# Moving a one-hot tile to ScalarE and turning the scores earlier in a graph attention stage

**Profile.** One profiled execution on the slowest core, in us unless ns is written; L12 is line 12 of the kernel. 1 busy time (PEld: TensorE's weight loads), 2 busy tenths in 40 slices (PEclk: granted clock), 3 DMA queues, 4 the chain that ended last, 5 costly groups with the idle time before them and its releaser, 6 DMA issues. The chain is left out here.

```text
span 2655.2 us, 38924 instructions
## 1 busy us (share of the span) xinstructions
PE 1815.6 (68%) x8961; PEld 1217.6 (46%) x8961; DVE 1941.0 (73%) x3898; ACT 1354.2 (51%) x4961; POOL 1004.3 (38%) x1064
## 2 busy tenths in 40 slices
PE   4991677777777644327999137677777777667998
PEld 1440455555555432214666014455555555444655
DVE  5658899999999848517453778798888988660591
ACT  1230388888887854412222112477778877724222
POOL 1330766666666500030000410767666666202000
PEclk9895799999999978558999569898889888877899
DMA  2110877777777801113221113777777777410001
GB/s 75 43 52 27 250 217 214 224 224 221 214 218 220 182 26 36 64 67 122 99 99 58 52 49 109 235 213 204 208 204 204 208 205 200 77 38 0 25 10 39
DMA packets 153532, 347.17 MB, mean 131 GB/s; under 512 B 32005, under 2 KB 64326, under 8 KB 152710
## 3 DMA queue, kind: packets, MB, share of 16 engines
q0 software_dynamic: 72800, 237.30, 31.1%
q1 hardware_dynamic: 80549, 107.76, 13.3%
HBM read 315.79 MB, written 29.17 MB: 130 GB/s over the span
## 5 line engine op out<-in xcount | busy, mean ns | idle before, releaser
L963 POOL DMA_INDIRECT L_att_ring<-kv_table,other_node x880 | 863.8, 982 | 597.4 <-issue 236.4
L1240 ACT ACTIVATE L_att_ring<-L_att_ring 128x64 f32<-128x64 f32 (+1 forms) x3520 | 805.8, 319 | 0.0
L1318 PE MATMUL L_att_pA<-L_att_ring,L_att_oh 128*128 128x260 f32 (+1 forms) x1760 | 521.6, 445 | 269.9 <-ACT L_att_ring L1240 94.0
L1318 PEld LDWEIGHTS L_att_pA<-L_att_ring,L_att_oh 128*128 128x128 f32 x1760 | 363.6, 219 | 392.9 <-issue 333.4
L1280 PE MATMUL L_att_pQ<-q_place,L_att_ohT 128*128 x2640 | 381.1, 291 | 46.9 <-issue 27.3
L1280 PEld LDWEIGHTS L_att_pQ<-q_place,L_att_ohT 128*128 128x128 bf16 x2640 | 253.2, 103 | 150.5 <-issue 95.1
L1031 DVE TENSOR_TENSOR L_att_ring<-L_att_pQ,L_att_ring 128x1024 f32<-128x1024 f32 x220 | 266.7, 1212 | 14.2 <-DMA L_att_ring<-kv_table,other_node 10.0
L1040 DVE TENSOR_REDUCE L_att_s<-L_att_ring 128x16 f32<-128x1024 f32 (+1 forms) x220 | 265.7, 1208 | 0.5
L1138 DVE TENSOR_TENSOR sums<-L_att_pA,sums 128x260 f32 (+1 forms) x440 | 185.0, 420 | 74.2 <-PE L_att_pA L1318 60.7
L1209 ACT ACTIVATE L_att_ring<-L_att_diff 128x64 f32<-128x64 f32 (+5 forms) x74 | 22.1, 321 | 320.3 <-DVE L_att_diff L1094 320.3
L1894 POOL DMA_INDIRECT combine_y<-expert_out,place x25 | 40.3, 1611 | 306.5 <-PEq L1886 296.1
(11 more groups left out here) (385 smaller groups left out, 2758.3 us busy)
## 6 DMA issues: line engine op xcount, KB each, us to landing
L_att_rows<-low_of_edge SPq DMA_DIRECT2D x112, 256.0 KB
experts_w<-in_L_ffn_w SPq DMA_DIRECT2D x16, 1024.0 KB
L_att_rows<-type_of_edge SPq DMA_DIRECT2D x56, 256.0 KB
L_att_ring<-kv_table,other_node POOLq DMA_INDIRECT x880
kv_table<-L_qkv SPq DMA_DIRECT2D x52, 256.0 KB, 2.0
L_att_starts<-segment_starts SPq DMA_DIRECT2D x336, 4.0 KB
expert_in<-gate_zeros SPq DMA_DIRECT2D x4, 1024.0 KB
experts_x<-expert_in SPq DMA_DIRECT2D x8, 512.0 KB
```

Source lines behind the costliest of these rows:

```text
L963: nc.gpsimd.indirect_dma_start(out=ring[:, sl % RING, 0:2 * D], out_offset=None, in_=dram.kv, in_offset=bass.IndirectOffsetOnAxis(ap=c.oth ...
L1240: last = nc.scalar.activation(v, v, ACT.Copy, scale=ring[:, i, 2 * D + h:2 * D + h + 1])
L1318: last = nc.tensor.matmul(pA[gp % 2][:, :], oh[j][:, i, :], ring[:, gq % RQ * QUAD + i, D:2 * D + H], start=i % 2 == 0, stop=i % 2 == 1)
```

**Timings so far.**

- time, median of three: 2650.21 us
- profiled execution: 2656.94 us, span 2655.2 us
- mean granted TensorE clock: 0.864
- busy, whole span: TensorE 68%, VectorE 73%, ScalarE 51%, GpSimd 38%
- 240 to 860 us (layer 0 attention): VectorE 570.11 us, ScalarE 454.73, TensorE 436.38, GpSimd 388.37; DMA share 0.73
- 1640 to 2220 us (layer 1 attention): VectorE 509.35 us, ScalarE 420.94, TensorE 412.00, GpSimd 398.21; DMA share 0.71

**Computes.**

```python
# layer 0: 4 heads of 64, keys moved by the edge's relation
mod_k = K[src] + 0.2 * rel[:, None, :]
scores = jnp.einsum('ehd,ehd->eh', Q[dst], mod_k) / D ** 0.5
seg_max = jax.ops.segment_max(scores, dst, num_segments=N)
ex = jnp.exp(scores - seg_max[dst])
denom = jax.ops.segment_sum(ex, dst, num_segments=N)
agg = jax.ops.segment_sum((ex / denom[dst])[:, :, None] * V[src], dst, num_segments=N)
# layer 1: 8 heads of 32, no relation, otherwise the same
```

**Modification.** ScalarE also forms the one-hot tile of quad 0, so that VectorE forms only that of quad 2. ScalarE forms those of quads 0 and 1 ahead of the chunk's exponents, and the flags of the next chunk, which came after the exponents, now come ahead of them too. TensorE turns the scores of a chunk right behind the next chunk's first queries, ahead of the sums of quads 1 and 2. In layer 0 one comparison over both tables replaces two. The last two parts and the first act through code that both layers share; the two tables exist in layer 0 only.

```diff
--- before.py
+++ after.py
@@ -869,7 +869,7 @@
     RQ = RING // QUAD
     TABLES = 2 if layer == 0 else 1
     SCALAR_WEIGHTS = (0, 1, 2, 3) if layer == 0 else (1, 3)
-    SCALAR_ONEHOTS = (1, 3)
+    SCALAR_ONEHOTS = (0, 1, 3)
     with ExitStack() as ctx:
         def sb(name, shape, dt):
             return ctx.enter_context(nc.sbuf_tensor(T + name, shape, dt))
@@ -1000,10 +1000,8 @@
                     dve.wait_ge(rows_in[u], (hh // 2 + 1) * 16 * TABLES)
                     if hh >= 2:
                         dve.wait_ge(q_ready, min((hh - 1) * HALF // 2, PAIRS))
-                    for k in range(TABLES):
-                        ins = nc.vector.tensor_scalar(ohT[u][:, k, :], rows[u][:, k, :], c.lane[:, 0:1], None,
-                                                      ALU.is_equal)
-                    ins.then_inc(ohT_made, 1)
+                    nc.vector.tensor_scalar(ohT[u][:, :, :], rows[u][:, :, :], c.lane[:, 0:1], None,
+                                            ALU.is_equal).then_inc(ohT_made, 1)
 
                 def keys_of(gq):
                     return ring[:, place(gq), 0:D]
@@ -1168,7 +1166,6 @@
                     if p < CHUNKS:
                         make_ohT(2 * p + 2)
                     relations(p, 2)
-                    onehot(e, 0)
                     accumulate(e - 1, 3, 0)
                     weight(e, 0)
                     product(p, 2)
@@ -1244,10 +1241,13 @@
                 aways = Steps(act, oh_away)
                 spread_flags(0)
                 for k in range(CHUNKS):
+                    onehot(k, 0)
+                    onehot(k, 1)
+                    spread_flags(k + 1)
                     exponents(k)
-                    spread_flags(k + 1)
                     for j in range(CQ):
-                        onehot(k, j)
+                        if j > 1:
+                            onehot(k, j)
                         weight(k, j)
 
             @block.tensor
@@ -1324,9 +1324,9 @@
                 for p in range(CHUNKS + 2):
                     e = p - 1
                     q_of_edges(p, 0)
+                    turn_scores(e)
                     sums(e - 1, 1)
                     sums(e - 1, 2)
-                    turn_scores(e)
                     q_of_edges(p, 1)
                     turn_maxima(e)
                     sums(e - 1, 3)
```

**Estimate beforehand.** VectorE was taken to set the pace of both attention stages, with GpSimd's gathers a near limit in the second. Savings of 42 and 38 us gave 2650 - 42 - 38 = 2570 us; predicted 2572 us, range 2545 to 2612.

**Outcome.** The edit saved 2.4% of the run time.

The kernel after takes 2587.28 us (median of four, 2585.13 to 2588.40) against 2648.90 us for the kernel before beside it: a ratio of 0.9764, 95% interval 0.9738 to 0.9789, 61.6 us saved. The forecast was 2572 us, between 2545 and 2612.

A forecast was written before the change was run, and what follows sets the result against it.

The forecast's parts named there:

- VectorE's tile: Both attention layers: one of VectorE's two one-hot tiles goes to ScalarE, freeing 0.68 us a chunk on VectorE.
- The scan's wait: First layer: VectorE's running maximum waits for turned scores, 25.6 us over 25 chunks; turning them earlier saves 1.02 us a chunk.
- The first layer, 42 us forecast: First attention stage: tile and scan wait give 47 us over 27.5 chunks, the comparison 2; 42 taken.
- the joined comparison: First layer: one comparison instead of two on VectorE saves little, guessed at 2 us.
- late queries: First layer: the queries behind the turned scores may come late, so only 42 us was taken.
- GpSimd's rate: Second layer: a gather takes 0.997 us plus 0.27 us of issue; this near limit cut 62 us to 38.
- The second layer, 38 us forecast: Second attention stage: all savings together about 2.3 us a chunk, 62 us; 38 taken because of GpSimd's gathers.
- one term of three: Second layer: 24.2 us of additions waiting for TensorE should shrink, beside 0.68 us a chunk and 13.9 us of scan waits.
- ScalarE's slack: ScalarE waits about 6.3 us a chunk for the differences, so two tiles, 3.8 us, fit ahead of the exponents.
- The slow rival: Early tiles wait for buffers, delaying exponents: 104 us in 55 chunks against 80 gained, 2674 us; slower by over 1%: 0.02.

**Why the prediction was right in its total and wrong in most of its terms.**

**The main cause.** The change saved 61.6 us, and the greater part of that comes with an edit that takes no work from VectorE: ScalarE forms quad 1's one-hot tile (1.26 + 0.63 us) and the next flags (0.39 us) in the time in which it waits for the differences, and no longer between the exponents and quad 1's weights. That edit alone on the kernel before gave 2604.69 us against 2648.84, 44.2 us less (34 to 51 by its interval), at the same mean granted TensorE clock (0.865 and 0.864). The weights then end earlier, and TensorE's sums wait less for them: 14.6 us instead of 67.8 over the first layer's stage, 5.4 instead of 23.1 in a stretch of the second. VectorE's additions and scan, which stand behind these sums, wait less in turn: in the second layer the additions' wait for TensorE fell from 42.6 to 10.4 us, in the first the scan's from 31.5 to 13.8. The opposite order points the same way: with all parts of the change kept, but ScalarE's tiles of quads 0 and 1 and the flags formed behind the exponents, the kernel took 2745.77 us, 158.5 us more than the change and slower than the kernel before. This order is not just the first edit undone, as quad 0's tile, which VectorE formed before, then delays the sums too (TensorE waited 78.0 us for it in the second layer), and the granted clock was lower (0.838).

**VectorE's tile, 0.68 us a chunk, 37 us in both layers.** This term failed. VectorE was busy 570 of 620 us, and the forecast took each microsecond freed there as a microsecond won. With quad 0's tile put back on VectorE and the rest of the change kept, the kernel took 2590.36 us, 3.1 us more, which the overlapping intervals do not tell from nothing. In the second layer 15.5 of the 19 us freed came back as idle time ahead of the additions. A busy share of 92% left room for waits of another loop: exponents, weights, sums, additions. This holds for a ring of 36 slots; with 40 slots in the first layer VectorE was busy 540 of 550 us (300 to 850 us), and what the tile is worth there was not measured.

**The scan's wait, 1.02 us a chunk in the first layer, credited to the turn.** The wait was real, its cause was not the order on TensorE alone. The sums ahead of the turn waited for ScalarE's weights; the forecast said so, but put the whole wait down to the turn and nothing, in this layer, to the earlier weights. With the weights early and the turn undone, the kernel took 2595.41 us, 8.1 us over the change, and the scan waited 11.4 us instead of 31.5 in the first layer. The turn alone on the kernel before gave 17.8 us (2633.91 against 2651.75), as its stages then waited for keys and for sums instead.

**The first layer, 42 us forecast, 27.9 measured.** The forecast set 2 us for the joined comparison, which took 44.5 us of VectorE instead of 49.7, and subtracted 7 for late queries (VectorE's wait for queries rose by 0.4 us only). The joined comparison was not run by itself: 6.2 of the 61.6 us are left for it, and for what the parts do to each other, when the early tile and flags (44.2), VectorE's tile (3.1) and the turn (8.1) are taken off. What came back in this layer were waits for gathered keys, 16.3 to 39.0 us, and the forecast weighed the gathers only for the second. The ring holds nine quads, so the keys of quad 1 take the slots of quad 0 two chunks earlier, which TensorE sums last in an iteration. GpSimd in the kernel after, around such a release:

```profile
492.46 0.94 POOL L963 DMA_INDIRECT L_att_ring<-kv_table,other_node  x1 [0.30 <-issue]
496.41 0.94 POOL L963 DMA_INDIRECT L_att_ring<-kv_table,other_node  x1 [3.01 <-PE L_att_pA L1318]
497.66 0.94 POOL L963 DMA_INDIRECT L_att_ring<-kv_table,other_node  x1 [0.30 <-issue]
498.91 1.17 POOL L963 DMA_INDIRECT L_att_ring<-kv_table,other_node  x1 [0.30 <-issue]
500.39 0.95 POOL L963 DMA_INDIRECT L_att_ring<-kv_table,other_node  x1 [0.31 <-issue]
```

and VectorE, which needs these four slots:

```profile
506.82 1.22 DVE L1016 TENSOR_TENSOR L_att_ring<-L_att_ring,L_att_pR 128x1024 f32<-128x1024 f32 x1 [2.02 <-DMA L_att_ring<-kv_table,other_node]
```

GpSimd stands 3.01 us until the sums free the slots, then issues four gathers, and VectorE waits 2.02 us for them. Counted along the timeline, VectorE's 14 waits for keys between 300 and 830 us all lie at quad 1 and make 21.2 us. With ten quads in the ring (40 slots, for which one of the three parts that the queries are split into was left out, the matmuls being as many) no wait for keys was left between 300 and 850 us, the stage fell from 686.7 to 657.1 us and the kernel to 2548.63 us. So it was the release of slots, and neither GpSimd's rate nor the transfers', that caused these waits. The Trainium skill (Perfetto Trace Analysis, Optimization Strategy) says that the same gap repeating on an engine that should be saturated can mean too little SBUF for the next tile; these traces agree: in the middle of the stage the gap repeated 14 times at 36 slots, 21.2 us, and not once at 40.

**The second layer, 38 us forecast, 43.5 measured.** Here the mechanism was named: the tile no longer delays ScalarE's weights, and the additions wait less. It was one term of three, and it was the one that paid: with the early tile and flags alone the stage took 647.3 us instead of 680.7, and the additions' wait for TensorE fell by 32.2 us. It held in the first layer as well (700.4 us instead of 714.6). GpSimd's rate, for which the forecast cut 62 us to 38, was not reached: GpSimd still waited 33.7 us for slots in the stage.

**ScalarE's slack.** Right in what came of it, too wide in size. The forecast read 6.3 us a chunk ahead of the exponents out of 101.0 us over 16 chunks, but 34.6 of these are the one wait at the start of the stage; the other 15 are 4.4 us each in the mean, hardly more than the 4.2 us of two tiles and the flags. They fitted: the idle time before the exponents fell from 157.4 to 78.2 us in the first layer and from 162.9 to 69.8 in the second, and in 27 of 28 chunks of either ScalarE still waited for the differences. The slow rival, early tiles that wait for their buffers, did not come about. The slow way that the runs did show, the same tiles behind the exponents (2745.77 us), was not among the rivals.

That the total fell into the range was in part luck. VectorE's tile was credited with 34 us too much (37 against 3.1); and the forecast had taken 31 us off its terms (49 to 42 in the first layer, 62 to 38 in the second) for late queries and GpSimd's rate, neither of which the traces show as the limit. The one error roughly covers the other.

**What to carry to other kernels.**

Ahead of moving work between engines, look at where on the receiving engine it will stand: work behind an operand that arrives late lengthens the loop through it, the same work ahead of that operand fills a wait. The Trainium skill (Perfetto Trace Analysis, Identifying the Most-Contended Engine) says to optimize the engine with the highest occupancy first; here that was VectorE, but its work was not what paid: taking 37 us from it brought 3.1 us, while a change of order on ScalarE, busy 73% of a stretch of the first layer (454.73 of 620 us), shortened VectorE's waits and brought 44.2. And when a loop gets shorter, ask which buffer is released last in it: that one can bind next, as quad 0's slots did here.

**What the runs showed that was not expected.**

Order alone, the tiles of quads 0 and 1 and the flags ahead of the exponents or behind them, moved the time by 158.5 us with as many instructions on every engine. Gathered keys arrive late even when issued without a break: in the rows above (GpSimd and VectorE around a release of slots) the last of four gathers is issued at 500.39 us and VectorE starts on them at 506.82 us after waiting, 6.4 us later, so a slot freed late costs the issue of four gathers and this time. One comparison of 2048 elements a partition took 795 ns in the mean where each of two of 1024 took 484 (in the first layer 44.5 us for 56, against 49.7 for 112, which overlap).
